# A quarter of the second adjacency product moved from the second attention step to the first

## The chip, the cores and the metric

One core of one Trainium2 chip runs the whole kernel. The metric is device time in microseconds, the median of repeated executions. The engines are TensorE (PE, with its weight loads as PEld), VectorE (DVE), ScalarE (ACT), GpSimd (POOL) and SyncE (SP), which here only issues DMAs.

## What is computed

A graph layer with 4096 nodes and 256 features, cut to what matters here:

```python
h = relu(layernorm(x))
S = adj + eye(n)                          # 4096 x 4096
Rf = S / S.sum(axis=1)[:, None];  Rb = S / S.sum(axis=0)[:, None]
Xf = Xb = Xa = h
for s in range(2):
    A = nucleus_softmax(Xa @ W1 @ W2 @ (Xa @ W3).T)   # keeps 0.9 of each row's mass
    Xf = Rf @ Xf                          # first pass: the stream
    Xb = Rb @ Xb                          # second pass: the "second adjacency product"
    Xa = A @ Xa                           # attention steps 0 and 1
    Z += Xf @ U1[s] + Xb @ U2[s] + Xa @ U3[s]
x = x + layernorm(h + Z) * gamma + beta
x = x + (adj != 0) @ (relu(layernorm(x)) @ W + b) / degree
```

In pass 0 Xf and Xb share one product S h, since only the scaling differs. In pass 1 they differ, so the second adjacency product multiplies the 4096 x 4096 matrix by 512 columns (256 of Xf, 256 of Xb).

## The kernel before

**Stages in order.** Constants and the input norm; `stream` "x", which reads the adjacency matrix once, splits each fp32 tile into an fp16 high and low half (ACT, POOL), multiplies both by the features on PE and stores the halves to DRAM as `hl_d`; `mix` "x", which makes the scaled features of pass 1 and stores their halves as `fbs_d`; `project` and `attention` for step 0; the same for step 1; the `mix` stages that gather Z; norms; and the last stream "sh".

**Attention.** `attention(nc, mem, step)` (from line 272) takes the 4096 rows in 32 tiles of 128, two tiles a turn (G = 2), so 16 turns. In turn k:

- PE (`pe_turn`, L445) makes the logits of turn k+1 (`pe_logits`, L391, in four chunks of 1024 columns, two PSUM buffers), and finishes turn k-1: `pe_turn_weights` (L403) transposes the weights of a row tile in eight groups of four blocks, `pe_product` (L414) multiplies them by the features, again in eight groups. Step 1 does both in two halves (HALVES = 2) of four groups each, step 0 in one.
- ACT (`act_turn`, L542) copies the transposed weights from PSUM (`act_weights`, L519), takes the exponentials of turn k+1 (`act_exp`), makes a mass (`act_mass`, L493 to L497), then, once DVE has found the threshold (L774), the factors of both row tiles (`act_sides`, L504 and L508), and copies results out (`act_out`, L526).
- DVE (`dve_turn`, L943) searches the threshold of each row of turn k (L632, L718, L723 and many small operations), multiplies factor and E of turn k-1 (`dve_weights`, L822), and copies the logits of k+1 out of PSUM (`dve_copy`, L574).

Turns 1 to 14 are a hardware loop with two turns in its body, so every second turn carries a jump. Where a row's search is left open, `dve_settle` repairs it; this depends on the data and happens in some turns.

**The second product** rides in step 1 only (`with_second`). In turn k it makes row tiles 2k and 2k+1, all 512 columns, in two PSUM banks (`ps_s`). `pe_second` (L424) handles one column tile e: for each of the two row tiles high x high, high x low and low x high, six matmuls of 512 columns; the 33rd piece adds the tile's own features through an identity. PE issues its work in the order written: one piece after each transpose group, one or two after each product group as long as there are pieces. Their operands come through a ring of three buffers (RB = 3) that SP fills, 128 KB of `hl_d` (L1053) and 256 KB of `fbs_d` (L1056) for each piece, once PE has released the slot (`ring_used`). ACT copies the two banks out at the end of its turn and stores them (`act_second`, L531). In step 0 SP has only the output stores (L1040).

## Time and profile before

| | |
|---|---|
| median of 3 runs | 4203.2 us (4200.7 to 4203.4) |
| the profiled execution | 4201.7 us, span 4199.9 us |
| mean granted TensorE clock | 0.893 |
| PE / DVE / ACT / POOL busy | 3120.4 / 2962.7 / 1844.4 / 299.0 us |
| window 680 to 1700 us (step 0): PE / DVE / ACT busy, DMA share | 739 / 872 / 728 of 1020 us, 0.01 |
| window 1790 to 3600 us (step 1): PE / DVE / ACT busy, DMA share | 1413 / 1470 / 786 of 1810 us, 0.41 |

Times in the trace count from the first instruction. Busy matmul time is modelled and overlaps at its ends; "idle before <-X" names what ended a wait. All matmuls are recorded at one helper line (L55), so they are told apart by the tile they write: `a_ps_l` logits, `a_ps_t` transposes (L410), `a_ps_o` product, `a_ps_s` second product.

### The profile page before, as it was taken

Reading aid. Unit: us, or ns where it says so; the run is one execution under the profiler, and the core shown is the slowest. Engines: PE = TensorE matmul, PEld = TensorE weight load, DVE = VectorE, ACT = ScalarE, POOL = GpSimd, SP = SyncE. Lnnn points to the kernel's source line nnn. Section 1 sums busy time; section 2 is a strip of 40 time slices with the busy share of each in tenths; the row PEclk is TensorE's granted clock in tenths of the full one; section 3 lists DMA queues with packets and bytes.
Section 4 is the critical chain, followed back from the end, with each engine's and each line's share of the span. In section 5 each row is a group of like instructions: output and inputs, shape, how many; then the busy total and the mean of one; then the engine's idle time right before and its main releaser. Section 6 shows DMA issues by size and latency. Waiting matters only on the chain. (4 is left out here: it accounts for less than half of the span.)

```text
span 4199.9 us, 59355 instructions
## 1 busy us (share of the span) xinstructions
PE 3120.4 (74%) x17028; PEld 2204.8 (52%) x17028; DVE 2962.7 (71%) x7586; ACT 1844.4 (44%) x1771; POOL 299.0 (7%) x167
## 2 busy tenths in 40 slices
PE   0999852777778777757399939759998988691888
PEld 0888730546556556514255525435555555571677
DVE  3444537888888888278888888988888883257533
ACT  2344416668677677144245524425455442202100
POOL 0777200000000000000000000000000000002000
PEclk9999986889888888979699979979999999895999
DMA  4999450000000000134144424424444443431576
GB/s 140 370 382 383 181 166 0 5 4 4 4 6 4 4 6 6 43 98 147 48 146 150 147 71 133 133 88 148 150 140 137 143 144 103 131 93 40 183 266 230
DMA packets 357040, 501.93 MB, mean 120 GB/s; under 512 B 28800, under 2 KB 229824, under 8 KB 356800
## 3 DMA queue, kind: packets, MB, share of 16 engines
q1 hardware_dynamic: 347584, 487.06, 34.9%
q10 hardware_dynamic: 9216, 12.59, 0.8%
q14 instruction: 201, 1.65, 0.1%
q8 instruction: 39, 0.64, 0.1%
HBM read 390.48 MB, written 109.05 MB: 119 GB/s over the span
## 5 line engine op out<-in xcount | busy, mean ns | idle before, releaser
L55 PE MATMUL a_ps_o<-VF,a_WT 128*128 128x256 f32 x4096 | 927.1, 381 | 0.0
L55 PEld LDWEIGHTS a_ps_o<-VF,a_WT 128*128 128x128 f32 x4096 | 778.4, 191 | 121.3
L55 PE MATMUL a_ps_s<-a_ring 128*128 128x512 f16 x3072 | 735.0, 380 | 40.0 <-DMA a_ring<-fbs_d 33.1
L519 ACT ACTIVATE a_WT<-a_ps_t 128x512 f32<-128x512 f32 x512 | 295.2, 596 | 1051.6 <-PE a_ps_t L410 1048.7
L55 PE MATMUL a_ps_l<-KH,QS 128*128 128x512 f16 x512 | 244.9, 478 | 584.5 <-DVE a_E L574 574.2
L55 PEld LDWEIGHTS a_ps_s<-a_ring 128*128 128x128 f16 x3072 | 291.8, 98 | 363.8 <-DMA a_ring<-fbs_d 64.3
L632 DVE SCALAR_TENSOR_TENSOR a_work<-a_E,a_point 128x4096 f32<-128x4096 f32 x96 | 430.1, 4480 | 39.3 <-issue 35.1
L55 PEld LDWEIGHTS a_ps_l<-KH,QS 128*128 (+1 forms) x512 | 57.7, 113 | 727.6 <-DVE a_E L574 649.6
L55 PE MATMUL sx_ps<-V,sx_hl 128*128 (+2 forms) x3072 | 348.7, 276 | 106.3 <-POOL sx_hl L1169 96.1
L410 PE MATMUL a_ps_t<-ident,a_factor 128*128 128x128 f32 x2048 | 319.9, 294 | 84.3 <-ACT a_WT L519 59.6
L55 PEld LDWEIGHTS sx_ps<-V,sx_hl 128*128 128x128 f16 x3072 | 299.7, 98 | 155.2 <-issue 97.4
L723 DVE MAX8 a_main_cand<-a_work 128x8 f32<-128x256 f32 x1120 | 372.8, 411 | 5.5 <-issue 0.4
L574 DVE TENSOR_SCALAR_CACHE_REDUCE a_E<-a_ps_l 128x1024 f32<-128x1024 f32 x256 | 306.7, 1223 | 65.7 <-PE a_ps_l L55 52.7
L410 PEld LDWEIGHTS a_ps_t<-ident,a_factor 128*128 128x128 f32 x2048 | 259.5, 151 | 174.5 <-ACT a_WT L519 88.1
L822 DVE SCALAR_TENSOR_TENSOR a_factor<-a_factor,a_E 128x4096 f32<-128x4096 f32 x64 | 283.1, 4425 | 89.3 <-ACT a_factor L508 86.3
L718 DVE SCALAR_TENSOR_TENSOR a_work<-a_E,a_upto 128x4096 f32<-128x4096 f32 x70 | 313.8, 4483 | 4.6
L1169 POOL TENSOR_TENSOR sx_hl<-sx_raw,sx_hl 128x1024 f16<-128x1024 f32 x128 | 272.4, 2129 | 101.5 <-ACT sx_hl L1157 101.5
L1224 DVE TENSOR_SCALAR_CACHE_REDUCE sx_pat<-sx_raw 128x1024 f16<-128x1024 f32 x128 | 155.4, 1220 | 158.6 <-DMA sx_raw<-adj_t_in 157.5
L1493 POOL TENSOR_TENSOR r_xin<-r_xin,vectors 128x256 f32 x32 | 25.7, 841 | 3341.4 <-DMA r_xin<-x_in 3341.4
L55 PE MATMUL sh_ps<-V,sh_pat 128*128 (+1 forms) x2048 | 234.6, 278 | 32.4 <-DVE sh_pat L1230 32.4
L55 PE MATMUL a_ps_l<-KL,QS 128*128 128x512 f16 x512 | 240.6, 470 | 0.0
L508 ACT ACTIVATE a_factor<-a_factor,a_frac 128x4096 f32<-128x4096 f32 x64 | 237.4, 3710 | 6.2 <-DVE a_frac L813 2.0
(247 smaller groups left out, 3644.8 us busy)
## 6 DMA issues: line engine op xcount, KB each, us to landing
a_ring<-fbs_d SPq DMA_DIRECT2D x544, 256.0 KB, 3.1
sx_raw<-adj_t_in SPq DMA_DIRECT2D x128, 512.0 KB, 5.8
hl_d<-sx_hl SPq DMA_DIRECT2D x128, 512.0 KB, 5.0
a_ring<-hl_d SPq DMA_DIRECT2D x512, 128.0 KB, 2.8
sh_raw<-adj_t_in SPq DMA_DIRECT2D x128, 512.0 KB, 4.4
VF<-rows_d SPq DMA_DIRECT2D x16, 512.0 KB, 7.4
fb_d<-a_second ACTq DMA_DIRECT2D x32, 256.0 KB, 2.0
mfb_rows<-fb_d SPq DMA_DIRECT2D x32, 256.0 KB, 2.6
```

The lines of the kernel that those rows point to most:

```text
L55: return nc.tensor.matmul(out, lhsT, rhs, start=start, stop=stop, skip_group_check=True)
L410: last = nc.tensor.transpose(ps_t[:, m % TS, b * P:(b + 1) * P], factor[q][:, j * P:(j + 1) * P], mem.ident[:])
L508: act.activation(factor[q][:], factor[q][:], ACT.Relu, bias=frac[:, q:q + 1]).then_inc(factor_ready, 1)
L519: act.activation(WT[:, m % HC], ps_t[:, m % TS], ACT.Copy).then_inc(wT_copied, 1)
L574: dve.tensor_scalar(E[p][q][:, h * LC:(h + 1) * LC], ps_l[:, h % 2], -1.0, None, ALU.mult, ALU.min, accum_out=nmax[p][:, q, h:h + 1]).then ...
L632: dve.scalar_tensor_tensor(work[:], E[p][q][:], at[:, 0, q:q + 1], E[p][q][:], ALU.is_gt, ALU.mult, accum_out=at[:, 1, q:q + 1])
L718: dve.scalar_tensor_tensor(work[:], E[p][q][:], upto[:, q:q + 1], E[p][q][:], ALU.is_le, ALU.mult, accum_out=w.low[:, q:q + 1])
L723: dve.max(w.cand[:, q, h, :], work[:, cols])
L822: dve.scalar_tensor_tensor(factor[q][:], factor[q][:], 1.0, E[p][q][:], ALU.min, ALU.mult).then_inc(weights_ready, 1)
L1169: pool.tensor_tensor(lo[s][:], raw[s][:], hi[s][:], ALU.subtract).then_inc(lo_ready, 1)
L1224: dve.tensor_scalar(pat[s][:], raw[s][:], 0.0, None, ALU.not_equal, ALU.add, accum_out=mem.degree[:, bass.ds(SLOTS * n + s, 1)]).then_inc( ...
L1493: pool.tensor_tensor(xin[:, t, :], xin[:, t, :], mem.rows[:, 1], ALU.add).then_inc(beta_added, 1)
```

## The change

The second product is split over both steps. Step 0 now takes row tiles 0 to 7, half a row tile a turn: turn k = 2h + p makes the 256 columns of half p of tile h, with three matmuls of 256 columns for each column tile and one piece after every transpose group and every product group. Step 1 takes tiles 8 to 31, one and a half tiles a turn: three matmuls of 512 columns and three of 256 (`UNITS`). The ring loads of step 0 are 64 KB of `hl_d` (pieces of 256 bytes) and 128 KB of `fbs_d` (pieces of 512 bytes); those of step 1 keep their sizes. `hl_d` is now laid out as [column tile, 128, 2, 4096], so that the stream's store writes pieces of 2 KB where it wrote 4 KB, and a turn can read any tile's columns. To make room in PSUM step 0 has one output accumulator in place of two (OB), and its output stores move from SP to ACT, as in step 1. The number of ring slots stays three.

```diff
@@ -280,8 +280,12 @@
     NTC = NT // TC
     HC = NTC // HALVES
     TS = 2 // HALVES
-    OB = 2 // HALVES
-    with_second = step == 1
+    OB = 1
+    FIRST = NT // 4
+    UNITS = ((((0, D),), ((D, 2 * D),)),
+             (((0, 2 * D), (0, D)), ((D, 2 * D), (0, 2 * D))))[step]
+    NU = len(UNITS[0])
+    SW = D if step == 0 else 2 * D
...
-        if with_second:
-            ring = [sb(f"ring{s}", [P, RING_WORDS], F16) for s in range(RB)]
-            ident16 = sb("ident16", [P, P], F16)
...
+        ring = [sb(f"ring{s}", [P, RING_WORDS // (2 - step)], F16) for s in range(RB)]
...
+        ps_s = [pb(f"ps_s{a}", [P, 2 * D]) for a in range(NU)]
...
-        def pe_second(pe, k, e):
...
 
             s = e % RB
             pe.wait_ge(ring_in[s], 32 * (NE // RB * k + e // RB + 1))
             if e == 0:
 
-                pe.wait_ge(second_read, 2 * k + 2)
-            for a in range(2):
+                pe.wait_ge(second_read, NU * k + NU)
+            halves = ring[s][:, 0:2 * NU * P].rearrange("p (h a c) -> p h a c", h=2, a=NU)
+            values = ring[s][:, 2 * NU * P:2 * NU * P + 2 * SW].rearrange("p (h c) -> p h c", h=2)
+            own = ring[s][:, 0:2 * NU * SW].rearrange("p (a h c) -> p a h c", a=NU, h=2)
+            for a, (lo_col, hi_col) in enumerate(UNITS[p]):
+                cols = slice(lo_col, hi_col) if step == 1 else slice(0, SW)
+                out = ps_s[a][:, 0:hi_col - lo_col]
                 if e < NT:
-                    hi = ring[s][:, a * P:(a + 1) * P]
-                    lo = ring[s][:, 2 * P + a * P:2 * P + (a + 1) * P]
-                    fh, fl = ring[s][:, 4 * P:8 * P], ring[s][:, 8 * P:12 * P]
-                    mm(nc, ps_s[a][:], hi, fh, e == 0, False)
-                    mm(nc, ps_s[a][:], hi, fl, False, False)
-                    last = mm(nc, ps_s[a][:], lo, fh, False, False)
+                    mm(nc, out, halves[:, 0, a], values[:, 0, cols], e == 0, False)
+                    mm(nc, out, halves[:, 0, a], values[:, 1, cols], False, False)
+                    last = mm(nc, out, halves[:, 1, a], values[:, 0, cols], False, False)
                 else:
-                    mm(nc, ps_s[a][:], ident16[:], ring[s][:, 8 * P * a:8 * P * a + 4 * P], False, False)
-                    last = mm(nc, ps_s[a][:], ident16[:], ring[s][:, 8 * P * a + 4 * P:8 * P * a + 8 * P], False, True)
+                    mm(nc, out, ident16[:], own[:, a, 0, cols], False, False)
+                    last = mm(nc, out, ident16[:], own[:, a, 1, cols], False, True)
...
@@ -457,24 +461,23 @@
                             if q == 0 and m == 4 // HALVES and not last:
                                 pe_logits(pe, k + 1, 1, range(2, 4))
                             pe_turn_weights(pe, k - 1, q, m)
-                            if with_second and e < NE:
-                                pe_second(pe, k, e)
+                            if e < NE:
+                                pe_second(pe, k, p, e)
                                 e += 1
                         if half == 0:
 
                             pe.wait_ge(out_ready, G * (k - 1) + q + 3 - OB)
                         for m in range(HC * half, HC * half + HC):
                             pe_product(pe, k - 1, q, m)
-                            for _ in range(1 + m % 2 if with_second and 2 * q + half < 3 else 0):
+                            for _ in range(1 if step == 0 else 1 + m % 2 if 2 * q + half < 3 else 0):
                                 if e < NE:
-                                    pe_second(pe, k, e)
+                                    pe_second(pe, k, p, e)
                                     e += 1
             elif not last:
                 pe_logits(pe, k + 1, 1, range(2, 4))
-            if with_second:
-                while e < NE:
-                    pe_second(pe, k, e)
-                    e += 1
+            while e < NE:
+                pe_second(pe, k, p, e)
+                e += 1
 
...
-            if with_second:
-                act.wait_ge(out_ready, t + 3)
-                act.dma_start(dst[t], out_sb[q][:]).then_inc(out_stored[q], 16)
-
-        def act_second(act, k):
+            act.wait_ge(out_ready, t + 3)
+            act.dma_start(dst[t], out_sb[q][:]).then_inc(out_stored[q], 16)
+
+        def act_second(act, k, p, h):
 
 
             act.wait_ge(ring_used, NE * k + NE + RB)
-            for a in range(2):
-
-                act.wait_ge(second_stored, 16 * (2 * k + a) + 16)
-                act.activation(second[:], ps_s[a][:], ACT.Copy).then_inc(second_read, 1)
-                act.wait_ge(second_read, 2 * k + a + 3)
-                act.dma_start(second_dst[2 * k + a], second[:]).then_inc(second_stored, 16)
...
+            for a, (lo_col, hi_col) in enumerate(UNITS[p]):
+                tile = h if step == 0 else FIRST + 3 * h + p + a
+
+                act.wait_ge(second_stored, 16 * (NU * k + a) + 16)
+                act.activation(second[:, 0:hi_col - lo_col], ps_s[a][:, 0:hi_col - lo_col], ACT.Copy).then_inc(second_read, 1)
+                act.wait_ge(second_read, NU * k + a + NU + 1)
+                act.dma_start(second_dst[tile][:, lo_col:hi_col], second[:, 0:hi_col - lo_col]).then_inc(second_stored, 16)
...
-            if with_second:
-                act_second(act, k)
+            act_second(act, k, p, h)
...
+        @block.sync
+        def _(sp):
+            with sp.Fori(0, NG // 2) as h:
+                for p in range(2):
+                    tile = h if step == 0 else FIRST + 3 * h + p
+                    for e in range(NE):
+                        s = e % RB
+
+                        sp.wait_ge(ring_used, 2 * NE * h + NE * p + e + 1)
+                        if e < NT:
+                            sp.dma_start(ring[s][:, 0:2 * NU * P].rearrange("p (h c) -> p h c", h=2),
+                                         mem.hl_d[e][:, :, bass.ds(P * tile, P * NU)]).then_inc(ring_in[s], 16)
+                        if step == 0:
+                            own = mem.fbs_d[e if e < NT else h].rearrange("p (h c) -> p h c", h=2)[:, :, p * D:(p + 1) * D]
+                            sp.dma_start(ring[s][:, (2 * P if e < NT else 0):(2 * P if e < NT else 0) + 2 * D].rearrange("p (h c) -> p h c", h=2),
+                                         own).then_inc(ring_in[s], 16 if e < NT else 32)
+                        elif e < NT:
+                            sp.dma_start(ring[s][:, 4 * P:12 * P], mem.fbs_d[e]).then_inc(ring_in[s], 16)
+                        else:
+                            for b in range(2):
+                                sp.dma_start(ring[s][:, 8 * P * b:8 * P * (b + 1)],
+                                             mem.fbs_d[FIRST + 3 * h + p + b]).then_inc(ring_in[s], 16)
...
+            def store_split(g, r, s):
+
+                sp.wait_ge(lo_ready, SLOTS * (RG * g + r) + s + 1)
+                sp.dma_start(mem.hl_d[SLOTS * r + s][:, :, bass.ds(IG * g, IG)], hl[s][:]).then_inc(hl_out[s], 16)
...
@@ -1523,7 +1516,7 @@
     mem.z_d = nc.dram_tensor("z_d", [N, D], F32).ap()
     mem.sx_d = nc.dram_tensor("sx_d", [N, D], F32).ap()
     mem.fb_d = nc.dram_tensor("fb_d", [N, 2 * D], F32).ap()
```

Besides, `turns` hands the pair's index h to each turn, the arguments of `load` and `store_split` name the column group and the tile, and what stood under `with_second` holds for both steps.

## Rows read from the trace of the kernel before

**Rows 1.** Busy time by window: stream, step 0, step 1.

```profile
215.00:255.00 40.00, 40.00 (x365) 35.25 (x363) 19.44 (x33) 18.20 (x33) 33.88 (x17) 1.00 1.03 419
1050.00:1155.00 105.00, 76.42 (x352) 55.68 (x352) 92.67 (x206) 72.40 (x61) 0.00 (x0) 0.85 0.01 4
2835.00:2940.00 105.00, 97.03 (x468) 60.23 (x467) 89.46 (x246) 54.55 (x43) 0.00 (x0) 0.98 0.50 148
```

**Rows 2.** Waits of VectorE in step 1, 1820 to 3442 us: total, times, longest.

```profile
DVE a_factor L822 <- ACT a_factor L508: 36.6, 11, 6.3
DVE a_E L574 <- PE a_ps_l L55: 18.3, 30, 0.8
```

**Rows 3.** Timeline of VectorE in step 1, three starts of L822.

```profile
2956.95 4.42 DVE L822 SCALAR_TENSOR_TENSOR a_factor<-a_factor,a_E 128x4096 f32<-128x4096 f32 x1 [5.56 <-ACT a_factor L508]
...
3052.76 4.43 DVE L822 SCALAR_TENSOR_TENSOR a_factor<-a_factor,a_E 128x4096 f32<-128x4096 f32 x1 [0.71 <-ACT a_factor L508]
...
3532.13 4.42 DVE L822 SCALAR_TENSOR_TENSOR a_factor<-a_factor,a_E 128x4096 f32<-128x4096 f32 x1 [37.08 <-ACT a_factor L508]
```

**Rows 4.** Timeline of TensorE in step 1.

```profile
2867.68 0.61 PE L55 MATMUL a_ps_l<-KH,QS 128*128 128x512 f16 x1 [5.37 <-DVE a_E L574]
...
3448.33 2.72 PE L55 MATMUL a_ps_s<-a_ring 128*128 128x512 f16 x6 [6.30 <-ACT a_second L538]
...
3469.79 2.75 PE L55 MATMUL a_ps_s<-a_ring 128*128 128x512 f16 x12
...
3475.50 1.47 PE L55 MATMUL a_ps_s<-a_ring 128*128 128x512 f16 x6 [0.79 <-DMA a_ring<-fbs_d]
```

**Rows 5.** Timeline of the DMA queue on SP, same stretch.

```profile
3471.42 0.55 SPq L1053 DMA_DIRECT2D a_ring<-hl_d  x1
3472.01 0.59 SPq L1056 DMA_DIRECT2D a_ring<-fbs_d  x1
```

**Rows 6.** Waits of VectorE in step 0, 680 to 1700 us.

```profile
DVE a_E L574 <- PE a_ps_l L55: 31.2, 50, 0.8
```

**Rows 7.** Timeline of VectorE in step 0, starts of L822 and L574.

```profile
1049.94 4.43 DVE L822 SCALAR_TENSOR_TENSOR a_factor<-a_factor,a_E 128x4096 f32<-128x4096 f32 x1 [0.17 <-issue]
1054.58 1.23 DVE L574 TENSOR_SCALAR_CACHE_REDUCE a_E<-a_ps_l 128x1024 f32<-128x1024 f32 x1 [0.21 <-issue]
...
1115.26 4.42 DVE L822 SCALAR_TENSOR_TENSOR a_factor<-a_factor,a_E 128x4096 f32<-128x4096 f32 x1 [0.16 <-issue]
...
1177.98 4.42 DVE L822 SCALAR_TENSOR_TENSOR a_factor<-a_factor,a_E 128x4096 f32<-128x4096 f32 x1 [0.17 <-issue]
```

**Rows 8.** Timeline of ScalarE in the same turn.

```profile
1088.55 0.46 ACT L526 ACTIVATE a_out<-a_ps_o,a_rsum 128x256 f32<-128x256 f32 x1
...
1092.93 1.08 ACT L519 ACTIVATE a_WT<-a_ps_t 128x512 f32<-128x512 f32 x2 [0.26 <-PE a_ps_t L410]
...
1105.63 3.72 ACT L508 ACTIVATE a_factor<-a_factor,a_frac 128x4096 f32<-128x4096 f32 x1
```

**Rows 9.** Timeline of TensorE in step 0: one turn, then the last turn.

```profile
1055.88 0.61 PE L55 MATMUL a_ps_l<-KH,QS 128*128 128x512 f16 x1 [9.18 <-DVE a_E L574]
...
1072.54 13.98 PE L55 MATMUL a_ps_o<-VF,a_WT 128*128 128x256 f32 x64
...
1631.60 6.30 PE L410 MATMUL a_ps_t<-ident,a_factor 128*128 128x128 f32 x32 [9.80 <-DVE a_factor L822]
...
1673.63 1.09 PE L410 MATMUL a_ps_t<-ident,a_factor 128*128 128x128 f32 x8 [3.14 <-DVE a_factor L822]
```

**Rows 10.** DMA issues by line: KB each, median us from issue to landing.

```profile
a_ring<-fbs_d SPq DMA_DIRECT2D x544, 256.0 KB, 3.1
...
mb_rows<-rows_d SPq DMA_DIRECT2D x32, 128.0 KB, 2.0
```

**Rows 11.** DMA packets: the stream from 215 to 255 us, then ACT's queue, whole run.

```profile
DMA packets 4607, 16.78 MB, mean 419 GB/s; under 512 B 511, under 2 KB 511, under 8 KB 4607
...
q10 hardware_dynamic: 9216, 12.59, 0.8%
```

More of the change, by code:

```diff
@@ L941, in dve_exchange, with dve_turn @@
                     dve_copy(dve, k + 1, o, q)
-        def dve_turn(dve, k, p, first, last):
+        def dve_turn(dve, k, p, h, first, last):
             o = 1 - p
@@ L1011, in _ @@
                 act_out(act, NG - 1, 1, q)
-            if with_second:
-                act.wait_ge(second_stored, 16 * (NT + 1))
-                for q in range(G):
-                    act.wait_ge(out_stored[q], 16 * (NG + 1))
+            act.wait_ge(second_stored, 16 * (NU * NG + 1))
+            for q in range(G):
+                act.wait_ge(out_stored[q], 16 * (NG + 1))
         @block.vector
```

98 lines of the change are left out of this document (33 added, 65 removed).

## The prediction

> **What bounds the kernel now.** I read the granted clock and span first, then the busy time in windows, then DVE's waits, and then the timelines of one turn. Both attention steps follow VectorE (DVE). In a window inside step 0 it is busy 92.7 of 105 us, TensorE (PE) 76.4 us. In step 1 the two are level, DVE 89.5 and PE 97.0 [rows 1]. The waits tell them apart. In step 1 DVE idles 36.6 us before L822, the product of factor and E, because ScalarE (ACT) has not finished the factor (L508), and 18.3 us before L574, the copy of the logits, because PE is late [rows 2]. From one L822 to the next is 95.8 us (3052.76 - 2956.95); the wait is 5.6 us in one turn and 0.7 us in the next, which carries the jump of the loop [rows 3]. The sum stays the same because PE holds the loop: ACT can start the factor only after the last transposes of the turn, and PE reaches these after 33 pieces of the second product. The last turn shows it plainest: DVE waits 37.1 us there [rows 3].
>
> In step 0 DVE waits for no factor until the last turn; turns are 65.3 and 62.7 us in alternation (from the starts of L822) and contain 31.2 us of waits for logits in all [rows 6, 7]. In the stream ahead of both, PE is busy 40.00 of 40 us and the DMA engines show 1.03 [rows 1]: both are full.
>
> **The units.** Less a modelled tail of 0.16 us, 64 matmul instructions of 256 fp32 columns take 13.82 us, 0.216 us each at full clock, and twelve of 512 fp16 columns 2.59 us, 0.216 us each too [rows 4, 9]. A transpose moves half as much as the first, 0.108 us. With 257 fp16 columns the stream issues 365 in 40 us, 0.11 us each [rows 1]. So a column tile e of the second product, which I call S, costs 6 x 0.216 = 1.30 us now, 3 x 0.216 + 3 x 0.108 = 0.97 us in step 1 after the change, and 3 x 0.108 = 0.32 us in step 0. T is four transposes (0.43 us), P the eight instructions of one product group (1.73 us).
>
> **Step 1, what goes.** 33 S at 3 x 0.108 = 0.32 us less are 10.7 us of PE a turn. Not all of it shortens the chain, because in the T stretches S waits for its ring slot. The cycle of a slot: last use ends at 3469.79 + 1.30 = 3471.09, the two issues on SP (0.55 and 0.59 us) start at 3471.42 and 3472.01, and S starts at 3475.50, 4.4 us after the use [rows 4, 5]. Walking four T and four S with this cycle gives 7.9 us now and 7.2 us after: 0.7 us a stretch where the columns alone would give 1.3. Three such stretches, the first with a filled ring (1.3 us) and three P stretches with six S each (1.9 us each) make 9 us a turn. That is more than any of the waits of a normal turn, so the 36.6 us go. What is late next is DVE itself: its own work is 95.8 - 5.6, about 90 us, in a turn without a jump.
>
> Given back: PE idles longer before the next logits. After an idle of 5.4 us in step 1 the first matmuls of the logits take 0.61 us, half clock; in step 0 the idle is 9.2 us, and DVE's waits for logits come to 31.2/15 = 2.1 us a turn against 18.3/14 = 1.3 us [rows 2, 4, 6, 9]. Step 1 will look like step 0 in this, +0.8 us in 11 turns, +9 us. (Three turns in which DVE repairs an open search hide this already.)
>
> The last turn: S starts at 3448.33 after waiting 6.3 us for ACT's read of the previous second product [rows 4]. The start moves with the earlier turn, and the chain from there to the factor shortens by 9 us and by the 4 us that ACT no longer trails: 13 us off the 37.1. Step 1 in sum: -36.6 + 9 - 13 = **-40 us**. Bounds: -49 with no loss of clock, -28 if the give-back doubles and the last turn gives only 9.
>
> **Step 0, what comes.** 33 S of 0.32 us, 10.7 us of PE a turn, which PE's idle time (28.6 of 105 us [rows 1]) would hold. But S stands in line between the transposes that ACT copies, so the question is ACT's chain. Ring cycle: the trace has no load of 256-byte pieces. Nearest rows: 3.1 us from issue to landing for 256 KB, 2.0 us for 128 KB in 1 KB pieces [rows 10]. I take 2.4 us for the half-size loads, 0.7 us off the cycle; with the two issues it is 3.6 us against 4.4 (ends: 3.3 and 4.4). Time 0 is the copy of the first logits, 4.64 us after the start of L822 (1054.58). Today:
> P of the first row tile ends at 31.8 (1072.54 + 13.8); ACT, busy with exponentials, takes its result at 34.0; eight transposes and copies end at 39.4; the Relu and Sign passes over E (L495, L497) take 7.8 us, the first factor 7.5 us more, to 54.8 (1105.63 + 3.72 - 1054.58). DVE wants it at 62.7 - 4.6 = 58.1 or, in the jump turn, 60.7: slack 3.3 and 5.9 us [rows 7, 8].
> After: T0 to T3 with S0 to S3; S3 waits for slot 0 and PE is free for the logits at about 10.4, no later than DVE lets it start them. T4 to T7 with three S between end at 17.8 (PE at half clock for a part, as now), S7 waits to 19.3, and P with eight S needs 8 x 2.05 = 16.4 us, to 35.7. Now PE is the one that is waited for (34.0 became 35.5). In the second T stretch only one slot is ready; S17, S18, S19 to S22 each wait for theirs, and the eight copies end at 45.4, 6.0 us later than today. That is over the slack by 2.7 us in one turn and just at it in the other: 65.4 us for both kinds, +1.4 us a turn on average. PE then ends its products at 62 and the next logits at 64, 1.4 us ahead of need.
> If the clock stays full through the first T stretch, 1.6 us of this go and the turn is again DVE's; if the logits run at half clock as today, 1.2 us come on top. I take +1.3 us for 14 turns, **+18 us**.
> The last turn of step 0 has no logits to hide behind: PE's chain from its first transposes (1631.60) to the next (1673.63) is 42.0 us with 3.1 us idle [rows 9]; with S it becomes 9.4 + 16.4 + 9.8 + 16.4 = 52 us, **+10 us**. Together +28 us. Edits with one answer: the first turn runs 33 S in a row at (3.6 + 0.33)/3 = 1.3 us, 43 us, under DVE's first turn, 0; the stores moved from SP to ACT add about 0.7 us twice a turn, where ACT waits for PE anyway, 0 (1.4 us a turn if that cover fails, which is in the upper end); the added wait of ACT for the turn's last S, behind which the next turn's copies stand, begins at about 66 us, when that S is done since 62, 0; one accumulator bank less (OB) makes P wait for an output copy that stands ahead of the transposes in ACT's order already, 0.
>
> **The stream.** hl_d is written in 2 KB rows in place of 4 KB. A 4 KB packet takes 1.03 x 16 x 40 / 4096 = 0.161 us; ACT's queue took 0.8% of 16 x 4199.9 us for its 9216 packets, of which 8192 carry 1 or 2 KB, 0.066 us for 1.5 KB on average [rows 1, 11]. On the line through both (0.038 us a KB) 2 KB costs 0.085, so two cost 0.009 more than one: 8 x 128 of these per engine, 9 us of DMA time. With PE and DMA both full the most of it shows, less what the pauses between column groups absorb: **+5 us** (0 to 9; below nothing it can't go, since no byte or packet leaves).
>
> **Sum.** -40 + 28 + 5 = -7 us on the profiled execution (4201.7 us, 1.5 us under the median): **4196 us** on the median of 4203.2. I forecast no change that a measurement of this kernel could tell (0.2%, 8.4 us).
>
> **Rivals.** (1) *Step 0 hides it.* PE, now busier, keeps its full clock, DVE's waits for logits shrink and the turn stays DVE's: step 0 costs only the 10 us of its last turn, perhaps less; -40 + 10 + 2 = -28, 4175 us. For it: in the full-clock stretches of step 1 the same order runs with waits of 1.3 us a turn. Against: the ring gaps of the second T stretch don't depend on the clock. After idles of 5.4 and 9.2 us the logits start at half clock [rows 4, 9]. The Trainium skill ("TensorE: Matmul & The Clock Gate", HAM oscillation) says that waits for DMA between short bursts bring the clock down too; by that the added waits for the ring would keep the half clock, and the sum would be that of rival 2.
> (2) *Step 0 becomes PE's and ACT's.* Place: S between the transposes of the second row tile. If the small loads need the 4.4 us of step 1 and the logits stay at half clock, the copies end 2.8 us later again and a turn takes about 68.2 us, +4.2 us: 14 x 4.2 + 13 + 5 - 40 = +36, 4239 us. It decides from a copy end over 3.4 us later than today. For it: the chain is serial, slack small. Against: these loads move half the bytes. The Trainium skill ("DMA: Bandwidth & Descriptors", Specifications) says that pieces under 512 bytes don't run at line rate; by that the 256-byte pieces of hl_d push toward this case, and no trace here shows their cost.
> (3) *Step 1 doesn't deliver.* PE falls to half clock so long that the 9 us a turn shrink to under 5; -20 instead of -40, 4216 us.
>
> **Chances.** Forecast 0.40 (its own range 4186 to 4208), rival 1 0.27, rival 2 0.27, rival 3 0.06. Range 4166 to 4239. Faster: rival 1 and 0.15 of the forecast case, 0.42; same: 0.22 and 0.05 from the edges of the others, 0.27; slower: 0.31.
>
> **What would show it.** DVE's waits for L508 in step 1 gone but for the last turn's, there about 24 us; turns of step 1 at 90 and 95 us. Step 0: L822 starts about 65.4 us apart without alternation, new waits for L508 of 1 to 4 us, S waiting for a_ring in the second T stretch; if those waits are absent rival 1 holds, if turns pass 67 us rival 2. The end of the stream up to 9 us later. A landing time of the step 0 ring loads outside 2 to 3.1 us, or waits of step 1 that stay, would prove me wrong.

## The result, and the profile after

The changed kernel takes **4217.5 us** (median of 10 runs), the kernel before 4201.2 us beside it (median of 10): ratio 1.0036, 95% interval 1.0026 to 1.0046. It is slower by 16 us. The forecast was 4196 us and no change that can be told, range 4166 to 4239. The profiled execution took 4218.6 us, span 4216.7, mean granted clock 0.900.

The line numbers of `attention` are two or three higher now (L822 is L824, L574 is L576, L508 is L511), those of the stream seven lower. The views of [rows 1], [rows 2] and [rows 6] for the changed kernel: first busy time by window (stream, step 0, step 1), then VectorE's waits in step 1 (1864 to 3470 us), then those in step 0 (690 to 1735 us).

```profile
215.00:255.00 40.00, 40.00 (x366) 35.27 (x364) 19.60 (x32) 18.34 (x32) 33.65 (x16) 1.00 1.04 409
1050.00:1155.00 105.00, 89.24 (x507) 65.54 (x506) 87.20 (x242) 76.18 (x58) 0.00 (x0) 0.97 0.39 104
2879.00:2984.00 105.00, 88.93 (x486) 60.64 (x485) 89.86 (x247) 53.23 (x43) 0.00 (x0) 0.97 0.54 155
```

```profile
DVE a_E L576 <- PE a_ps_l L55: 25.6, 41, 0.8
...
DVE a_factor L824 <- ACT a_factor L511: 3.6, 4, 1.6
```

```profile
DVE a_factor L824 <- ACT a_factor L511: 53.5, 17, 12.5
...
DVE a_E L576 <- PE a_ps_l L55: 12.0, 20, 1.7
```

This is the exchange: 36.6 us of VectorE's waits for the factor in step 1 became 3.6, and step 0, which had none in its normal turns, has 53.5, of which 12.5 stand in its last turn. VectorE's timeline shows it turn by turn, two starts of L824 in step 0, then the start for the last turn of step 0 and of step 1 ([rows 3] and [rows 7] answer to it):

```profile
1136.09 4.43 DVE L824 SCALAR_TENSOR_TENSOR a_factor<-a_factor,a_E 128x4096 f32<-128x4096 f32 x1 [1.63 <-ACT a_factor L511]
...
1201.37 4.43 DVE L824 SCALAR_TENSOR_TENSOR a_factor<-a_factor,a_E 128x4096 f32<-128x4096 f32 x1 [3.20 <-ACT a_factor L511]
...
1712.89 4.42 DVE L824 SCALAR_TENSOR_TENSOR a_factor<-a_factor,a_E 128x4096 f32<-128x4096 f32 x1 [12.53 <-ACT a_factor L511]
...
3550.86 4.43 DVE L824 SCALAR_TENSOR_TENSOR a_factor<-a_factor,a_E 128x4096 f32<-128x4096 f32 x1 [29.01 <-ACT a_factor L511]
```

From one L824 to the next the normal turns of step 0 take 64.1 to 67.4 us, 65.5 on average; the two kinds still differ, by 1.3 us on average where it was 2.7. TensorE's timeline of the second transpose stretch of one of them shows why:

```profile
1113.90 0.50 PE L55 MATMUL a_ps_s<-a_ring 128*128 128x256 f16 x3 [1.94 <-DMA a_ring<-fbs_d]
...
1116.09 0.50 PE L55 MATMUL a_ps_s<-a_ring 128*128 128x256 f16 x3 [0.48 <-DMA a_ring<-fbs_d]
...
1117.72 0.50 PE L55 MATMUL a_ps_s<-a_ring 128*128 128x256 f16 x3 [0.69 <-DMA a_ring<-fbs_d]
```

SP's queue in the same stretch issues one load after another, with pauses of 0.5 us at most:

```profile
1111.33 0.55 SPq L1041 DMA_DIRECT2D a_ring<-hl_d  x1
1111.93 0.69 SPq L1045 DMA_DIRECT2D a_ring<-fbs_d  x1
1112.86 0.55 SPq L1041 DMA_DIRECT2D a_ring<-hl_d  x1
1113.46 0.60 SPq L1045 DMA_DIRECT2D a_ring<-fbs_d  x1
1114.57 0.55 SPq L1041 DMA_DIRECT2D a_ring<-hl_d  x1
1115.17 0.60 SPq L1045 DMA_DIRECT2D a_ring<-fbs_d  x1
```

**The account by stages.** The tables here and at the end of the experiments cut the span at the start of the column-sum reduction after the stream (L1287 before), at the thresholds (L774 before) of turns 0, 14 and 16 (counted from step 0's first; turn 16 is step 1's first) and 31, its last; profiled executions, us. The first column is the stage up to that point, the last runs to the end of the span. A profiled execution can lie several us off the median of its kernel (six slots 4183.9 against 4175.9, c_inter 4176.8 against 4168.1, b_layout 4218.2 against 4204.8), so the tables say where time goes, and what a variant is worth is taken from the medians.

| kernel | stream | to 0 | 0 to 14 | 14 to 16 | 16 to 31 | to the end | median of all runs |
|---|---|---|---|---|---|---|---|
| before | 469.2 | 247.6 | 896.7 | 275.7 | 1601.1 | 709.7 | 4201 |
| after | 477.7 | 250.3 | 913.3 | 291.9 | 1583.8 | 699.7 | 4217.5 |
| change | +8.5 | +2.8 | +16.6 | +16.2 | -17.3 | -10.0 | +16 |

Up to VectorE's long wait in the last turn step 1 gives -25.4 (its end at 3550.86 against 3532.13 is +18.7, against +44.1 at turn 16). So the sum is +8.5 + 2.8 + 16.6 + 16.2 - 25.4 - 1.9 = +16.8 us, the difference of the two spans. Summed over the idle times on VectorE's timeline, step 1's 25.4 are: factor waits of the normal turns -33.0 (39.6 to 6.6, the turn before the last included), wait of the last turn -8.1 (37.1 to 29.0), logit waits +7.3 (16.8 to 24.1), idle time before instructions that waited for nothing visible +7.2 (66.8 to 74.0), busy time +1.5; the rest is rounding.

### The profile page after: what moved, and what is told of

The parts are those of the page before. It is cut to its first block and busy times, and to the rows that moved or that the text cites. A ratio compares the mean times of both kernels' runs of the same rounds, so it can differ in the third digit from the quotient of the medians.

```text
span 4216.7 us, 65096 instructions
## 1 busy us (share of the span) xinstructions
PE 3140.1 (74%) x18596; PEld 2309.7 (55%) x18596; DVE 2964.4 (70%) x7586; ACT 1858.4 (44%) x1788; POOL 299.1 (7%) x167
## 5 line engine op out<-in xcount | busy, mean ns | idle before, releaser
L55 PE MATMUL a_ps_s<-a_ring 128*128 128x256 f16 (+1 forms) x4608 | 845.0, 315 | 210.0 <-DMA a_ring<-fbs_d 197.2
L55 PE MATMUL a_ps_o<-VF,a_WT 128*128 128x256 f32 x4096 | 960.3, 380 | 0.0
L55 PEld LDWEIGHTS a_ps_o<-VF,a_WT 128*128 128x128 f32 x4096 | 754.0, 191 | 101.4
L55 PEld LDWEIGHTS a_ps_s<-a_ring 128*128 128x128 f16 x4608 | 431.6, 99 | 513.6 <-DMA a_ring<-fbs_d 283.1
L634 DVE SCALAR_TENSOR_TENSOR a_work<-a_E,a_point 128x4096 f32<-128x4096 f32 x96 | 430.1, 4481 | 42.4 <-issue 38.2
L824 DVE SCALAR_TENSOR_TENSOR a_factor<-a_factor,a_E 128x4096 f32<-128x4096 f32 x64 | 283.2, 4425 | 94.0 <-ACT a_factor L511 92.0
L576 DVE TENSOR_SCALAR_CACHE_REDUCE a_E<-a_ps_l 128x1024 f32<-128x1024 f32 x256 | 306.2, 1223 | 55.6 <-PE a_ps_l L55 43.1
L412 PEld LDWEIGHTS a_ps_t<-ident,a_factor 128*128 128x128 f32 x2048 | 250.4, 145 | 83.9 <-ACT a_WT L522 32.3
L511 ACT ACTIVATE a_factor<-a_factor,a_frac 128x4096 f32<-128x4096 f32 x64 | 237.4, 3710 | 5.6 <-DVE a_frac L815 1.2
L487 ACT ACTIVATE a_junk<-a_E,a_nmh 128x4096 fp8e4<-128x4096 f32 x64 | 237.4, 3709 | 4.4
```

What stands on the lines that cost most here:

```text
L55: return nc.tensor.matmul(out, lhsT, rhs, start=start, stop=stop, skip_group_check=True)
L412: last = nc.tensor.transpose(ps_t[:, m % TS, b * P:(b + 1) * P], factor[q][:, j * P:(j + 1) * P], mem.ident[:])
L487: act.activation(junk[:], E[p][q][:], ACT.Exp, bias=nmh[:, q:q + 1], scale=-0.5, accum_out=sums[p][:, 1, q:q + 1], saturate=False)
L511: act.activation(factor[q][:], factor[q][:], ACT.Relu, bias=frac[:, q:q + 1]).then_inc(factor_ready, 1)
L576: dve.tensor_scalar(E[p][q][:, h * LC:(h + 1) * LC], ps_l[:, h % 2], -1.0, None, ALU.mult, ALU.min, accum_out=nmax[p][:, q, h:h + 1]).then ...
L634: dve.scalar_tensor_tensor(work[:], E[p][q][:], at[:, 0, q:q + 1], E[p][q][:], ALU.is_gt, ALU.mult, accum_out=at[:, 1, q:q + 1])
```

## The experiments

Theories: what step 0 paid is the **cycle of a ring slot** (use, two issues on SP, landing, next use), or the **work** on TensorE and ScalarE; what step 1 lacked is **the clock** ahead of the logits, or **the ring** there too. Given are medians of 4 to 11 executions and the ratio to the kernel before with its interval; the stages stand in a table at the end.

**Parts of the change alone.** The layout of the halves in the kernel before:

```diff
-    mem.hl_d = nc.dram_tensor("hl_d", [NSTEP, P, 2, IG], F16).ap()
+    mem.hl_d = nc.dram_tensor("hl_d", [NT, P, 2, N], F16).ap()
```

> The kernel before, with only the new layout of the fp16 halves: the stream stores them in two runs of 2 KB a partition instead of one run of 4 KB, and step 1's ring fetches its halves out of the new array. Nothing of the second product is moved. Theory A (the layout carries the whole of the stream's loss and costs step 1's ring nothing): the ready sign of the norms comes 8 to 9 us later than in the kernel before, as in the changed kernel, all turns of step 0 and step 1 keep their lengths, total +8 to +9 us, about 4210. Theory B (the halves are also fetched more slowly out of rows of 16 KB, and part of what step 1 failed to gain is lost there): total +12 us or more, the landing of a 128 KB halves load over 2.8 us, and longer waits on the PE's ring.

4204.8 us, 1.0012 (1.0003 to 1.0021): +3.5 us in the medians, under both theories' numbers; steps 0 and 1 kept their lengths within 2 us, so the ring's side of theory A held. Its profiled execution took 4218.2 us, with the stream's end at 483.9; what makes it 13 us longer than the median is open.

The two small edits that I had costed at nothing:

```diff
-    OB = 2 // HALVES
+    OB = 1
...
-            if with_second:
-                act.wait_ge(out_ready, t + 3)
-                act.dma_start(dst[t], out_sb[q][:]).then_inc(out_stored[q], 16)
+            act.wait_ge(out_ready, t + 3)
+            act.dma_start(dst[t], out_sb[q][:]).then_inc(out_stored[q], 16)
```

> The kernel before with two small edits of the change alone, both in step 0: one output bank instead of two, and the output tiles stored from ScalarE's queue instead of SP's. Theory A (the forecast's zero): the turns of step 0 keep 62.8 and 65.3 us, total within 3 us of the kernel before, 4198 to 4204. Theory B (the 2.75 us that the changed kernel, and its variant without step 0's share, lost between the norms and the first threshold, and some of step 0's loss, come from these two): 4204 to 4210, the stretch from the norms to the first threshold about 250 us instead of 247.6.

4200.7 us, 1.0000 (0.9991 to 1.0009). Nothing, theory A.

The changed kernel without step 0's share (the second product of eight row tiles is left out, with its loads, copies and stores):

```diff
         def pe_second(pe, k, p, e):
+            if step == 0:
+                return
```

> The changed kernel without step 0's share of the second product: its loads, matmuls, copies and stores are gone, and the eight row tiles that it would have written are filled with other data, so that a quarter of the second product is left out. It isolates step 1's gain and the stream's loss. Theory A (step 0's share costs what step 0 showed, and nothing in step 1): step 0's turns go back to the lengths of the kernel before, the whole of 33 us that step 0 gave away comes back, time 4217.5 - 33 = about 4184, with step 1 at -25 us as in the changed kernel. Theory B (step 1 gains less because it comes out of step 0 in another state of the clock and of its phases): step 1 itself gets shorter too, toward the -40 us that was forecast, and the time is about 4170.

4187.5 us, 0.9962 (0.9948 to 0.9975). Step 0 is back, and step 1 (16 to 31: 1586.3) is not better than in the changed kernel. Theory A: step 1's shortfall is its own; step 0's share costs 30 us, where 33 had been expected.

**Step 0: ring or work.** Six slots (two small tiles of the norms give up their memory during attention to make room); the same six loaded once, with no traffic in step 0, so that the loads that its eight row tiles need are left out; and, with three slots, one matmul a piece instead of three. The edit of the first:

```diff
+    RB = (6, 3)[step]
...
-            s = e % RB
-            pe.wait_ge(ring_in[s], 32 * (NE // RB * k + e // RB + 1))
+            n = NE * p + e
+            s = n % RB
+            pe.wait_ge(ring_in[s], 32 * (2 * NE // RB * h + n // RB + 1))
```

> The changed kernel with six ring slots instead of three in step 0 (a slot is 1.5 KB a partition; step 1 keeps three). Nothing else differs. Theory A (the cycle of a ring slot, from its use to its next use, is what lengthens step 0's turns): the PE's waits for the ring in step 0 go from 111.7 us to under 20, the vector engine's turns go back to about 62.8 and 65.3 in alternation, and step 0 gives back 15 to 20 of its 33 us; time about 4200. Theory B (the columns that step 0's turns gained on PE and the copy on ScalarE are what costs, and the ring waits lie beside them): the ring waits go, the turns stay within 0.3 us of the changed kernel's, time within 4 us of it. The last turn should be shorter under both by at most 5 us.

> The kernel with six ring slots in step 0, whose slots are now loaded once, ahead of step 0, and then used by all 16 passes without a wait: the same matmuls with no ring traffic and no ring wait in step 0 (so the second product of the first eight row tiles is wrong data). It tells the ring from the columns. Theory A (with six slots the ring's cost is nearly gone, and what is left in step 0 is the columns and the better clock): turns as with six slots, 61.8 and 64.6 us, time within 4 us of its 4176. Theory B (the loads and the waits of 13 us that are left on PE still cost): turns under 61.5 and 64.0, time 4168 or less, the wait of the last turn for the factors back at 3.7 us.

> The changed kernel with one matmul in each piece of step 0's second product instead of three; its loads, waits and copies stay, and two thirds of the product of step 0's eight row tiles (the terms with low halves) are left out. Theory A (the cycle of the ring slot sets step 0's turns): a piece is waiting for its slot anyway, so that the turns change by under 0.3 us and the waits for the ring grow by what the matmuls lose; time within 4 us of the changed kernel's. Theory B (PE's columns set them): 66 x 2 x 0.107 us less at the full clock is some 14 us of work over a pass of 32 pieces times 16 turns at 0.2 us, so 16 turns x 32 x 0.2 = 100 us of PE time less; the turns go back to those of the kernel before and the time to about 4195.

Six slots: **4175.9 us**, 0.9946 (0.9933 to 0.9960), 42 us under the changed kernel; loaded once 4175.4 (0.9938, 0.9925 to 0.9952); one matmul 4210.4 (1.0016, 1.0007 to 1.0025). Waits of TensorE and VectorE in step 0 (716 to 1700 us), changed kernel and then six slots:

```profile
PE a_ps_s L55 <- DMA a_ring<-fbs_d: 102.2, 122, 3.0
...
DVE a_factor L824 <- ACT a_factor L511: 38.0, 15, 3.2
```

```profile
DVE a_E L577 <- PE a_ps_l L55: 15.9, 25, 0.8
...
PE a_ps_s L55 <- DMA a_ring<-fbs_d: 13.0, 20, 1.2
```

It is the ring: with its waits gone step 0 gives back 28.8 us in turns 1 to 14 (913.3 to 884.5) and 12.0 in its end (291.9 to 279.9). Two thirds of the matmuls less give only 5.0 and 2.2, while TensorE's waits for the ring grow to 122 us, as theory A of that run had it, though the median fell by 7 us, more than its 4. Loaded once, it is theory A too. And turns 1 to 14 are now 12 us shorter than in the kernel that has no second product there. Neither theory had that. VectorE's waits for logits fell by 14 us (29.9 before, 15.9 now, same window), and the windows (740 to 1600 us, before and then c_inter below) show a higher clock:

```profile
740.00:1600.00 860.00, 645.70 (x3025) 483.29 (x3024) 750.36 (x2036) 628.42 (x498) 0.00 (x0) 0.87 0.01 5
```

```profile
740.00:1600.00 860.00, 753.72 (x4348) 582.09 (x4349) 756.22 (x2050) 646.04 (x512) 0.00 (x0) 0.93 0.37 107
```

**The layout side by side.** High and low halves of a tile next to each other: the store is one run of 4 KB again, a ring load one run of 512 B or 1 KB. With six slots (c_inter) and with the change's three (a_inter3):

```diff
-            hl = [sb(f"hl{s}", [P, 2, IG], F16) for s in range(SLOTS)]
+            hl = [sb(f"hl{s}", [P, TPG, 2, P], F16) for s in range(SLOTS)]
...
-    mem.hl_d = nc.dram_tensor("hl_d", [NT, P, 2, N], F16).ap()
+    mem.hl_d = nc.dram_tensor("hl_d", [NT, P, NT, 2, P], F16).ap()
```

> Six ring slots in step 0, and the halves laid out so that high and low stand side by side, tile by tile (128 high, 128 low): the stream's store is again one run of 4 KB a partition, and a ring load takes 512 B (step 0) or 1 KB (step 1) a partition in one run instead of two. Theory A (the change's layout cost the stream 3.5 us in the medians by its two runs of 2 KB): the norms' ready sign at 469 to 473 us, the issue of a halves load 0.34 us instead of 0.55, time 3 to 6 us under six slots alone, about 4171. Theory B (the stream's loss is from elsewhere, or the strided writes of ScalarE and GpSimd in SBUF cost as much): no gain, 4174 or above.

> The changed kernel, three ring slots as it has, with nothing but the halves laid out side by side (high 128, low 128, tile by tile). It tells what can be had without memory. Theory A (a slot's cycle is made of two issues, 0.55 to 0.6 us each, and the landing; the halves' issue falls to about 0.35 and their landing by some tenths, some 0.3 us of a cycle of 3.6): the ring waits of step 0 fall from 102 us to about 80, its turns by 0.5 us, the stream by 3 to 6 us; time 4200 to 4207. Theory B (the landing of the other load sets the cycle, so that nothing changes in step 0): only the stream's part, 4211 to 4214.

c_inter **4168.1 us**, 0.9924 (0.9911 to 0.9938); a_inter3 4198.4, 0.9995 (0.9986 to 1.0004), 19 us under the changed kernel with no memory spent; its turns 1 to 14 take 897.4 us, as long as before the change, and TensorE's waits for the ring in step 0 fall from 102 to 76 us. Theory A of both in kind, and both gained more than it said (4171 and 4200 to 4207; the turns of a_inter3 1.1 us each, not 0.5). SP's queue in a turn of step 0, changed kernel and then a_inter3: the halves' issue falls from 0.54 to 0.34 us (their landing from 2.3 to 1.9).

```profile
1101.66 0.54 SPq L1041 DMA_DIRECT2D a_ring<-hl_d  x1
1102.25 0.61 SPq L1045 DMA_DIRECT2D a_ring<-fbs_d  x1
```

```profile
1099.84 0.34 SPq L1041 DMA_DIRECT2D a_ring<-hl_d  x1
1100.23 0.55 SPq L1045 DMA_DIRECT2D a_ring<-fbs_d  x1
```

The other load in one run too (c_fbs) brought nothing: 4171.9 us, 0.9927 (0.9914 to 0.9941). The landing fell from 2.5 to 2.3 us, and six slots hide it; the time is 3.8 us over c_inter's, a little outside the 3 us of theory A.

> The kernel c_inter with the other load of step 0's ring in one run too: the rows of the first product stored so that the 256 high and 256 low values of a column half stand side by side, 1 KB a partition in one run instead of two of 512 B; the matmuls of step 1 then read their 512 columns as two runs of 256. Theory A (the six slots hide the landing anyway): time within 3 us of 4168, the issue 0.35 instead of 0.55 us, the landing of 128 KB about 2.2 instead of 2.5 us. Theory B (fewer descriptors leave DVE's instructions that wait for nothing visible, 20 us in step 0, shorter): 4160 or below.

**Step 1: ring.** Its ring loaded once, so that the loads that the last 24 row tiles need are left out; and four slots of 3 KB in the memory of three of 4 KB. The second edit, in its main lines:

```diff
-    RB = (6, 3)[step]
+    RB = (6, 4)[step]
+    NE = NT + NU
```

> The kernel c_inter with step 1's ring loaded once, ahead of step 1, and used by all its passes without a wait: no ring traffic and no ring wait in step 1 (the second product of the last 24 row tiles is wrong data). In the changed kernel PE's waits for the ring in step 1 had grown from 20 to 87 us. Theory A (part of what step 1 failed to gain lies in them: the pieces got shorter, the slots' cycle did not): the last turn's wait of VectorE for the factors falls from 29 to about 24 us, the factor waits that are left in normal turns go, step 1 is 8 to 12 us shorter, time about 4158. Theory B (they all lie beside VectorE's work): time within 3 us of 4168, with longer idle stretches ahead of the logits.

> The kernel c_inter with four ring slots in step 1 instead of three, in the same memory (slots of 3 KB instead of 4 KB; the two rows of the finish come as two pieces, so that a pass has 34 pieces). c_once1 showed that step 1's ring costs 25 us; this tells its waits from its traffic, which stays. Theory A (half of it are the waits of the slots' cycle in the factors' transposes, at the last two turns above all): ring waits of PE in step 1 from 57 to under 20 us, the last turn's wait for the factors from 29 to 22 us, time 4168 - 12 = about 4156. Theory B (it is the traffic, which slows VectorE's instructions that show no wait for anything): time within 4 us of 4168, ring waits gone all the same.

c_once1 4142.7 us, 0.9860 (0.9845 to 0.9875), 25 us under c_inter, more than I expected; c_rb4 **4162.8**, 0.9906 (0.9890 to 0.9921), -5, between its two theories: TensorE's waits for the ring fell from 56.6 to 3.9 us and the last turn's wait to 22.4, as theory A had it, the time by less than half of its 12. Waits of 1900 to 3480 us, c_inter and then c_once1:

```profile
PE a_ps_s L55 <- DMA a_ring<-fbs_d: 56.6, 76, 2.5
...
DVE a_work L635 <- issue: 22.4, 7, 3.8
DVE a_point L629 <- issue: 20.0, 7, 3.9
```

```profile
DVE a_work L635 <- issue: 17.4, 7, 2.9
...
DVE a_point L629 <- issue: 8.2, 6, 1.5
```

The waits of the last turn for the factor (3440 to 3600 us), in the kernels c_inter, c_rb4 and c_once1 in turn:

```profile
DVE a_factor L825 <- ACT a_factor L512: 32.0, 2, 29.1
```

```profile
DVE a_factor L826 <- ACT a_factor L513: 25.3, 2, 22.4
```

```profile
DVE a_factor L825 <- ACT a_factor L512: 24.4, 2, 21.4
```

Two things, then. The slots' cycle costs 7 us at the last turn and 4 in the turn before it (79.3 to 75.4), which four slots take away; the medians show 5 of these 11, and the waits of L629's line grew by 3 meanwhile. The rest of the 25 goes with the traffic: while the ring moves data, VectorE instructions that wait for nothing visible start later, 17 us more in two groups of c_inter than without loads. What in the traffic delays them is open.

**The clock ahead of the logits.** More work in step 1's product stretches (matmuls with zero weights); they turned out to be of 512 and 256 columns, 5.5 us a turn, not the 3 to 4 of the expectation:

```diff
                     mm(nc, out, halves[:, 0, a], values[:, 1, cols], False, False)
+                    if fill and e > 0:
+                        mm(nc, out, zero16[:], values[:, 0, cols], False, False)
```

> The kernel c_inter with work that computes nothing added in step 1: in the stretches of the product matmuls each piece of the second product gets one more matmul of 256 or 128 columns per unit with zero weights, some 3 to 4 us of PE per turn. Theory A (step 1's clock fell from 0.91 to 0.88 because PE had less to do, and that is what raised the logit waits from 18 to 29 us): the granted clock of step 1 goes up toward 0.90, the logit waits fall by 5 to 10 us, the time falls by 3 to 8 us against c_inter. Theory B (the extra columns delay the factors' transposes, or the clock of the logit stretch is not set by them): logit waits within 2 us, time the same or up to 5 us longer.

4180.7 us, 0.9958 (0.9944 to 0.9971), 12.6 us worse than c_inter. The clock rose from 0.87 to 0.89 in step 1, the logit waits did not fall (24.3 us), and the factor waits rose from 4.1 to 19.0 us: theory B, with a higher price than its 5 us. So a higher mean clock did not shorten the logit waits; the next runs ask whether the idle stretch right ahead of the logits does. Timeline of c_inter in step 1, the logits at half clock after an idle stretch of 11 us:

```profile
3242.69 0.61 PE L55 MATMUL a_ps_l<-KH,QS 128*128 128x512 f16 x1 [11.11 <-DVE a_E L577]
3243.09 0.63 PE L55 MATMUL a_ps_l<-KL,QS 128*128 128x512 f16 x1
...
3246.99 0.38 PE L55 MATMUL a_ps_l<-KL,QS 128*128 128x512 f16 x1
```

So the fillers went into that stretch, between the second and third chunk of logits (fp16 form; the counts are those of c_warm2):

```diff
-                pe_logits(pe, k + 1, 0, range(4))
+                pe_logits(pe, k + 1, 0, range(2))
+                for _ in range(0 if first else ((16, 30), (24, 44))[step][p]):
+                    mm(nc, ps_t[:, 0, 0:512], mem.QS[:, 0:P], mem.KH[:, 0:512], True, True)
+                pe_logits(pe, k + 1, 0, range(2, 4))
```

> The kernel before, with matmuls that compute nothing put where PE stands idle ahead of the logits: between the second and the third chunk of logits of a turn's first tile, 36 or 48 fp32 matmuls of 256 columns in step 0 (0.215 us each at the full clock: 7.7 and 10.3 us in idle stretches of 9.2 to 9.5 and 12.1 to 12.6 us) and 20 in step 1 (4.3 us in stretches of 5.3 us). It tests what the logit waits come from, in the kernel before, with nothing of the change. Theory A (the clock is halved because PE stood idle just before, and the logits at half clock are what VectorE waits for, 31 us in step 0 and 18 in step 1): the logit waits fall below 15 us in all, the time by 20 to 35 us, to about 4172. Theory B (the waits have to do with the transfer of the first chunks and not with the clock, or the fillers delay the logits): logit waits within 5 us of 49.5, time 4198 or above.

> The kernel c_inter (six ring slots in step 0, high and low halves side by side) with the same fillers: in step 0 16 and 30 of them (3.4 and 6.4 us, in idle stretches of 4.3 and 7.3 to 8.1 us), in step 1 24 and 44 (5.2 and 9.5 us, in stretches of 6.1 to 7.9 and 11.1 to 12.7 us). Theory A (as in b_warm; the clock that step 1 lost was lost in the longer idle stretch ahead of the logits): logit waits from 43 to under 15 us, step 1's turns 1 to 2 us shorter, time about 4145. Theory B: within 5 us of 4168.

b_warm gave 4306.9 us (1.0251, 1.0237 to 1.0265), and c_warm, the same on c_inter, 4292.8 (1.0219, 1.0205 to 1.0233): a plain miss of size. An fp32 matmul is two instructions of 0.216 us, and the fillers ran 8 us a turn over the stretch:

```profile
859.70 20.88 PE L55 MATMUL a_ps_t<-VF,ident 128*128 128x256 f32 x96
```

> b_warm again with the size put right: an fp32 matmul is two in the records, so that b_warm's fillers took 20.9 us where 10.3 were meant, and ran over the idle stretch by 8 us a turn. Now each filler is one fp16 matmul of 512 columns, 0.215 us: 7.7 and 10.3 us in step 0's stretches of 9.2 and 12.2 us, 4.3 us in step 1's of 5.4. Theory A (the half clock after an idle stretch is what the logit waits come from): logit waits from 49.5 to under 15 us, time 20 to 35 us less than the kernel before, about 4172. Theory B: logit waits within 5 us, time 4195 or above.

> c_warm with the size put right in the same way: 3.4 and 6.4 us of fillers in step 0, 5.2 and 9.5 us in step 1. Theory A: logit waits from 43 to under 15 us, time 4168 - 25 = about 4143. Theory B: within 5 us of 4168.

At the right size b_warm2 took **4180.5 us**, 0.9950 (0.9936 to 0.9963), 21 us under the kernel before with nothing of the change in it (its profiled execution took 8871.7 us, so no waits are read from it), and c_warm2 4154.7, 0.9889 (0.9874 to 0.9904), 13 under c_inter. Its logit waits are 20 us instead of 43. Theory A has the direction of both; of the size b_warm2 has the lower end (20 to 35) and c_warm2 half of its 25 us, though its logit waits fell by 23. In some turns an idle rest of 2 to 3 us was still followed by half clock (2.72 us in one). That the waits shrink by the clock is shown in c_warm2; in b_warm2 only the time says so.

**All together.** Side by side, six and four slots, fillers of 16 and 30 in step 0 and 38 and 62 in step 1:

> The kernel c_rb4 (halves side by side, six ring slots in step 0 and four in step 1) with fp16 fillers ahead of the logits as in c_warm2: 16 and 30 in step 0, 38 and 62 in step 1, where the idle stretches are now 9.2 to 10.3 and 15.2 to 18.5 us. Theory A (the two parts are worth what each was alone, -5 for the slots and -13 for the fillers): 4168 - 18 = about 4150, logit waits near 20 us in all. Theory B (with fewer waits for the ring PE has longer idle stretches, so that the fillers are worth more): 4145 or below.

**4139.8 us**, 0.9851 (0.9835 to 0.9867), faster than both kernels, and by 10 us more than the parts alone: theory B, though this kernel also has more fillers in step 1 than c_warm2. The stages:

| kernel | stream | to 0 | 0 to 14 | 14 to 16 | 16 to 31 | to the end |
|---|---|---|---|---|---|---|
| b_layout | 483.9 | 249.1 | 897.0 | 275.6 | 1602.9 | 707.9 |
| a_no0 | 485.1 | 251.3 | 897.8 | 277.0 | 1586.3 | 697.6 |
| six slots | 479.7 | 250.4 | 884.5 | 279.9 | 1584.0 | 703.5 |
| a_once | 477.4 | 249.1 | 884.0 | 280.0 | 1583.6 | 700.5 |
| one matmul | 481.1 | 250.2 | 908.3 | 289.7 | 1582.9 | 699.1 |
| a_inter3 | 471.2 | 248.9 | 897.4 | 293.3 | 1583.0 | 698.1 |
| c_inter | 472.3 | 250.0 | 888.8 | 278.8 | 1582.0 | 703.1 |
| c_rb4 | 473.8 | 250.9 | 884.7 | 282.7 | 1576.2 | 698.0 |
| c_once1 | 471.7 | 248.9 | 887.3 | 280.2 | 1562.2 | 695.5 |
| c_warm2 | 471.7 | 249.3 | 875.3 | 284.8 | 1565.8 | 704.4 |
| c_all | 471.8 | 249.6 | 877.1 | 278.4 | 1571.2 | 693.4 |

## Why the prediction was wrong

The sum of -7 became +17 on the profiled execution, a miss of 24 us. Of it 14.6 lie in step 1, 6.2 in the last turn of step 0, 3.5 in the stream and 2.8 in a stretch that the sum does not have; the turns of step 0 (-1.4) and the end (-1.9) erred the other way. The places of gain and cost were those of the forecast case; the time still lies in the stated range (4166 to 4239), but the change is a loss where none was forecast.

- **"Step 1 in sum: -40 us", the failed step: -25.4.** The factor waits of the normal turns went nearly as argued, -33.0 of -36.6. The give-back before the logits was +7.3 (forecast +9). The last turn gave 8.1, not 13: it waits 29 us, forecast 24. I walked the transposes with the cycle of 4.4 us and took the stretches as shortened; but TensorE's waits for slots in 1900 to 3480 us rose from 19.5 to 85.4 us, and in the last turns nothing hides them. Shown on c_inter's layout by c_rb4: with 3.9 us of ring waits left the last turn waits 22.4 us, and the 4.1 us of factor waits that c_inter has in normal turns are gone too. So the ring's waits are some 8 of the 15 us that were missing. The others are the +7.2 us of waits for nothing visible and +1.5 us busy, for which the sum had no term. In the profiled executions with the whole second product in step 1 (before, b_edits, b_layout) such waits are 66 to 69 us, in those with three quarters of it 72 to 77, in c_once1 59. So they depend on the ring's traffic; that they grew by the change for that reason is argued only.
- **Step 0, turns: +18 forecast, +16.6 measured, in part by luck.** L824 starts are 65.5 us apart on average (65.4 forecast), new waits 0.9 to 3.2 us, and S3 and S7 waited 1.35 and 1.33 us. But two errors of the walk cancel. In the turn from 1070.56, counted as in the prediction, P of the first row tile ran from 17.9 to 34.1 us and not from 19.3 to 35.7, since TensorE kept its full clock in the transposes; the prediction names this case, and has the turn back at VectorE's pace in it. The second transpose stretch took 11.5 us and not 9.7, so that the copies ended at 45.6 (45.4 forecast). There the slots came back 3.5 to 4.8 us after their use, mostly over 4.2, where 3.6 was assumed: the loads of three slots queue up behind each other on SP, two issues of 0.55 and 0.60 us for each piece, and the fixed cycle of the walk has no room for that queue. a_rb6 and a_once show that it was the cycle and not the columns.
- **Step 0, last turn: +10 forecast, +16.2 measured.** From its first transposes to the next is 58.5 us (1663.51 to 1721.98), forecast 52. The first S stood 3.8 us behind ACT's copy of the previous product, a wait that I had read in step 1 [rows 4] and not carried over, and the pieces after it ran at half clock. Six slots take 12 of the 16 us.
- **Stream: +5 (0 to 9) forecast.** +8.5 in the profiled execution, +3.5 in the medians of b_layout. In the six profiled executions with runs of 2 KB the stream ended at 477 to 485 us, in those with 4 KB, b_warm2 aside, at 469 to 474. Which of the two numbers holds for the median of the changed kernel is open.
- **Not in the sum:** +2.8 us between the stream and the first threshold. It stands in every variant of the change (+1.0 to +3.7), not in b_edits, and b_layout has +1.5; what it is stays open. **Costed at nothing and so measured:** the two edits of b_edits.
- **A reading.** "95.8 - 5.6" takes the wait of another turn: the turn of 95.8 us ends with the wait of 0.7, the one with the wait of 5.6 is 95.2 us. The result, about 90, stands; the short turns of the changed kernel are 90.0 to 92.1 us.
- **Rivals.** The number of rival 1 (4175 us) came out with six slots (4175.9), and part of its mechanism too: TensorE keeps a high clock (0.95) and the logit waits shrink. That the numbers agree is luck: its sum has -40 for step 1 where -23 was measured, 0 for the turns of step 0 where -12 was, and +10 for the last turn where +4 was. With the three slots of the change the clock was high as well (0.97) and the ring still cost its 16 us, so the deciding argument against it, that the ring's gaps don't depend on the clock, was right, and the half clock that the forecast kept in the first transposes was not there. Of the two rules weighed there, the one on pieces under 512 bytes (the Trainium skill, "DMA: Bandwidth & Descriptors", Specifications) bears on the layout: 64 KB in pieces of 256 bytes landed in 2.3 us, in pieces of 512 bytes in 1.9 us. The trace agrees in direction, and it did not lead to rival 2: of the slots that TensorE waited for in step 0 (740 to 1600 us), half came back within 3.75 us of their use. The one on the clock (the Trainium skill, "TensorE: Matmul & The Clock Gate", HAM oscillation) tells of waits of about 3 to 5 us between short bursts. The 122 waits for the ring in step 0 lasted 0.8 us on average and 3.0 at most, so the prediction stretched it too far: the granted clock was 0.97 with 102 us of them. Rival 3's number for step 1 (-20) was nearer than the forecast's, but not by its mechanism, the clock alone.

## What to carry to other kernels

A piece of work moved under another engine's cover takes its supply with it: when pieces get shorter and the buffers' cycle (use, issue, landing) stays, the ring and not the matmul sets the pace, so work out the cycle in every stage that the edit touches, the queue that all slots share and the emptiest turns (first and last) included, and try depth and one-run layouts before judging the move. Here the move was worth -25 us with three more slots (4175.9 against 4201.3) and +16 without. When a gain and a cost of tens of us are added to a sum near zero, an error of a third in one of them decides the sign: here -25 for -40.

## What was not expected of the hardware

- More work on TensorE made a stage faster: a_once has the matmuls of the second product in step 0 and a_no0 has none; turns 1 to 14 take 884.0 and 897.8 us. The granted clock is 0.94 against 0.86 (740 to 1600 us), and VectorE's waits for logits are 18 against 31 us.
- VectorE's waits for nothing visible (L629 and L635) went from 42.4 to 25.6 us when the ring's loads stopped. What in the traffic delays them is open.
- A load of 64 KB in runs of 512 bytes instead of 256, with 0.34 us of issue instead of 0.54 and 1.9 us of landing instead of 2.3, comes 33 times a turn. The layout that brings it is worth 19 us in the medians (a_inter3); by the stages 15.9 of them are turns 1 to 14 of step 0 and 6.5 the stream, whose stores changed too.
